# VectorE transposes the attention sums in blocks of 32 and DMA carries them to rows of tokens

## The diff under test

The job "out" is gone. VectorE transposes `acc` itself, each block of 32 x 32 by itself, into `sums_q`: a partition then holds a head (its 32-row block) and a token within 32, and the columns hold tile, quarter of a tile, and column. VectorE normalises from there into `att_q`, which lies over `parts_cos`. Once a batch 16 DMA copies for each kind of attention (one for each head and quarter, with runs of 32 columns) bring it to rows of tokens, `att_cos` (over `parts_rope`) and `att_causal`; for the second batch's causal attention it is 16 copies for each half. The heads then lie in another order, so `w_o` is loaded in 16 pieces and GpSimd adds the COS result in four operations a batch and no longer once an iteration. The bank of sums is 7, and the other seven form one pool from which steps and jobs take banks by an assumed time at which each comes free. Units and jobs stand at explicit places (step, and before or after the step's units), where a rule stood before. At the end the causal attention of the second batch is transposed after the fourth up-product of the first chunk and projected after the fifth, where it was transposed before the first and projected after the first. Blank lines of the diff are left out.

```diff
@@ the places of units and jobs @@
     return kind == CAUSAL and half == j // CT
-def unit_steps(iters):
-    at = []
-    for n in range(iters * UNITS_AN_ITERATION):
-        it, u = divmod(n, UNITS_AN_ITERATION)
-        last = it * STEPS + LAST_STEP[u]
-        step = last + (3 if on_diagonal(u) else 2)
-        if n:
-            step = max(step, at[-1] + (3 if UNITS[u][2] == 0 else 1))
-        at.append(step)
-    for n, (kind, half, j) in enumerate(UNITS * iters):
-        if kind == CAUSAL and j == half * CT + 2:
-            at[n] = at[n + 1]
-    return at
-UNIT_STEP = unit_steps(ITERS)
+UNIT_STEPS = (6, 7, 9, 11, 13, 16, 18, 20, 22, 22, 25, 26, 28, 30, 32, 34, 36, 39, 42, 42, 44, 44, 47, 49, 51, 53, 55, 55)
+UNIT_STEP = [it * STEPS + step for it in range(ITERS) for step in UNIT_STEPS]
 UNITS_AT = {}
...
     UNITS_AT.setdefault(_step, []).append(_n)
-END = UNIT_STEP[-1] + 1
+END = UNIT_STEP[-1]
 MAX_FILLS = [((4, 0, 512, False),), ((5, 0, 512, False),), ((6, 0, 512, False),), ((7, 0, 512, False),),
...
 MAX_JOBS = [(pair, fill) for fill in range(len(MAX_FILLS)) for pair in range(2)]
-EARLY = 10
 FIRST_JOBS = [("rope", 0, 0), ("rope", 0, 1)]
-EARLY_STEPS = (30, 32, 34, 36, 38, 40, 42, 44, 47, 49)
-MAX_STEPS = (8, 10, 12, 14, 16, 18, 20, 22)
+MAX_PLACES = ((-26, 0), (-25, 1), (-22, 0), (-21, 0), (-19, 1), (-16, 0), (-2, 1), (0, 0), (1, 1), (6, 1), (8, 0), (10, 0), (12, 0), (14, 0), (15, 1), (17, 0), (19, 0), (21, 1))
+NEG_MAX_PLACE = (25, 0)
+ROPE_PLACES, COS_PLACES = ((-13, 1), (-3, 0)), ((-5, 0), (25, 1))
 FIRST_MAX_STEPS = (6, 7, 8, 10, 11, 13, 14, 16, 17, 18, 19, 20, 21, 22, 23, 25, 26, 27)
+FIRST_NEG_MAX_PLACE, FIRST_ROPE_PLACES, FIRST_COS_PLACES = (29, 0), ((12, 0), (15, 0)), ((30, 0), (31, 1))
+EARLY, EARLY_STEPS = 10, (30, 32, 34, 36, 38, 40, 42, 44, 47, 49)
+def max_place(it, n):
+    if it == 0:
+        return FIRST_MAX_STEPS[n], 0
+    if it == 1 and n < EARLY:
+        return EARLY_STEPS[n] - STEPS, 0
+    step, place = MAX_PLACES[n]
+    return (max(step, n - EARLY), place) if it == 1 else (step, place)
 def jobs_of(it):
-    more = it < ITERS - 1
-    out = [(37, 0, ("out", it, 1)), (46, 0, ("out", it, 2))]
-    if it == 0:
-        out += [(step, 0, ("max", 0, n)) for n, step in enumerate(FIRST_MAX_STEPS)]
-        out += [(24, 0, ("out", 0, 0)), (29, 0, ("neg_max", 0, 0)), (12, 0, ("rope", 1, 0)), (15, 0, ("rope", 1, 1))]
-        out += [(step, 0, ("cos", 1, n)) for n, step in enumerate((28, 30))]
+    base = it * STEPS
+    out = []
+    out += [(base + step, place, ("max", it, n)) for n in range(len(MAX_JOBS)) for step, place in (max_place(it, n),)]
+    step, place = NEG_MAX_PLACE if it else FIRST_NEG_MAX_PLACE
+    out += [(base + step, place, ("neg_max", it, 0))]
+    if it < ITERS - 1:
+        for kind, places in (("rope", ROPE_PLACES if it else FIRST_ROPE_PLACES), ("cos", COS_PLACES if it else FIRST_COS_PLACES)):
+            out += [(base + step, place, (kind, it + 1, n)) for n, (step, place) in enumerate(places)]
     else:
-        out += [(step, 0, ("max", it, EARLY + n)) for n, step in enumerate(MAX_STEPS)]
-        out += [(24, 0, ("out", it - 1, 3)), (24, 0, ("out", it, 0)), (26, 0, ("neg_max", it, 0))]
-        if more:
-            out += [(3, 0, ("rope", it + 1, 0)), (4, 0, ("rope", it + 1, 1))]
-            out += [(step, 0, ("cos", it + 1, n)) for n, step in enumerate((26, 28))]
-    if not more:
-        out += [(3, 0, ("att", it, 0)), (4, 0, ("att", it, 1)), (28, 0, ("wo", it, 0)), (32, 0, ("wo", it, 1))]
-    if more:
-        out += [(step, 0, ("max", it + 1, n)) for n, step in enumerate(EARLY_STEPS)]
-    return sorted(out, key=lambda x: x[:2])
-JOBS = [(-1, 0, job) for job in FIRST_JOBS]
-for _it in range(ITERS):
-    JOBS += [(_it * STEPS + step, place, job) for step, place, job in jobs_of(_it)]
-JOBS += [(END, 0, ("out", ITERS - 1, 3))]
+        out += [(base + 3, 0, ("att", it, 0)), (base + 4, 0, ("att", it, 1)), (base + 28, 0, ("wo", it, 0)), (base + 32, 0, ("wo", it, 1))]
+    return out
+JOBS = [(min(step, END), place if step < END else 0, job) for it in range(ITERS) for step, place, job in jobs_of(it)]
+JOBS = [(-1, 0, job) for job in FIRST_JOBS] + sorted(JOBS, key=lambda x: (x[0], x[1], x[2][0] == "max", x[2]))
 JOBS_AT = {}
...
     JOBS_AT.setdefault((_step, _place), []).append(_n)
-SLOTS = ((0, 1), (2, 3))
-AUX_BANKS = (5, 6, 7)
+FREE_AT = {0: -9.0, 1: -9.0, 2: 0.3, 3: 0.3, 4: 1.5, 5: 1.5, 6: 1.5}
+SUMS_BANK = 7
+READ_AFTER = {"scores": (2.0, 2.0), "max": (1.2, 2.0)}
 SLOT, STEP_READ = [], []
...
 _exps, _fills = {}, {}
+def _later(pair):
+    return max(FREE_AT[bank] for bank in pair), -min(FREE_AT[bank] for bank in pair), pair
+def _take(at, kind):
+    after = READ_AFTER.get(kind, (1.3,))
+    if kind == "scores":
+        banks = min(((bank, bank + 1) for bank in range(6)), key=_later)
+    else:
+        banks = sorted(sorted(FREE_AT, key=lambda bank: (FREE_AT[bank], bank))[:len(after)])
+    for bank, steps in zip(banks, after):
+        FREE_AT[bank] = at + steps
+    return banks
 def _read(banks):
...
@@ -168,12 +175,8 @@
...
     FIRST_FILL.append(len(FILL_BANK))
-    for i in range(2 if kind == "max" else 1):
+    for bank in [2 + len(FILL_BANK)] if step < 0 else _take(step + place / 2, kind):
         m = len(FILL_BANK)
-        if step < 0:
-            bank = 2 + m
-        else:
-            bank = AUX_BANKS[(m - len(FIRST_JOBS)) % 3]
         FILL_READ.append(_read((bank,)))
...
@@ -181,10 +184,9 @@
...
     if 0 <= _n < ITERS * STEPS:
-        _step = _n % STEPS
-        SLOT.append(_step % 2)
-        STEP_READ.append(_read(SLOTS[SLOT[_n]]))
-        for _bank in SLOTS[SLOT[_n]]:
+        SLOT.append(_take(_n, "scores"))
+        STEP_READ.append(_read(SLOT[_n]))
+        for _bank in SLOT[_n]:
             _exps[_bank] = _n + 1
...
@@ -248,9 +250,8 @@
...
         neg_max_parts = sb("neg_max_parts", [P, P])
-        out_t = sb("out_t", [P, SEQ])
-        recip = sb("recip", [P, 2, CT, GROUP])
-        att_cos = sb("att_cos", [P, SEQ_TILES, GROUP * HD])
+        sums_q = sb("sums_q", [P, CT, GROUP, 32])
+        recip = sb("recip", [P, CT, GROUP])
         att_causal = sb("att_causal", [P, TILES, DIM])
...
@@ -259,6 +260,16 @@
...
         w_2 = parts_rope[:, 0:EXPERTS * HIDDEN].rearrange("p (e d) -> p e d", d=DIM)
+        att_q = [[parts_cos[:, b * SEQ_TILES * 4 * P:(b + 1) * SEQ_TILES * 4 * P].rearrange(
+            "p (t x) -> p t x", x=4 * P)[:, :, kind * P:(kind + 1) * P].rearrange("p t (q c) -> p t q c", q=4)
+            for kind in (COS, CAUSAL)] for b in range(BATCH)]
+        rope_size = SEQ_TILES * ROPE_HEADS * HALF_COLS
+        att_cos = [parts_rope[:, (b + 1) * rope_size - SEQ_TILES * DIM:(b + 1) * rope_size].rearrange(
+            "p (t c) -> p t c", c=DIM) for b in range(BATCH)]
         room = probs[:, :, :, :].rearrange("p a h s -> p (a h s)")
@@ -293,13 +304,13 @@
...
         ps = ctx.enter_context(nc.psum_tensor("ps", [P, 8, BANK], F32))
-        acc = ps[:, 4, :]
+        acc = ps[:, SUMS_BANK, :]
         def aux(fill):
...
         def slot(n):
-            return ps[:, SLOTS[SLOT[n]][0]:SLOTS[SLOT[n]][0] + 2, :]
+            return ps[:, SLOT[n][0]:SLOT[n][0] + 2, :]
         x_landed = [sem(f"x_landed{i}") for i in range(CHUNKS)]
...
@@ -353,6 +364,9 @@
...
         v_causal_padded = sem("v_causal_padded")
+        attention_normalised = sem("attention_normalised")
+        cos_by_token = [sem(f"cos_by_token{b}") for b in range(BATCH)]
+        causal_by_token = [sem(f"causal_by_token{i}") for i in range(3)]
         ffn_in_done = {n: sem("ffn_in_" + n) for n in (
...
@@ -413,7 +427,10 @@
...
             sp.dma_start(sin_t[:, :], sin_table).then_inc(tables_landed, 16)
-            sp.dma_start(w_o[:, :], wo).then_inc(rest_landed, 16)
+            for g in range(GROUPS):
+                for h in range(GROUP):
+                    to, of = (h * GROUPS + g) * HD, (g * GROUP + h) * HD
+                    sp.dma_start(w_o[to:to + HD, :], wo[of:of + HD, :]).then_inc(rest_landed, 16)
             sp.dma_start(w_gate[:, 0:EXPERTS], gate).then_inc(rest_landed, 16)
...
@@ -456,12 +473,27 @@
...
                 lay_out_queries(rope_laid[it % 2], q_causal_t[it % 2], parts_t["rope"])
+            def move_attention(signal, to, of, tiles):
+                for h in range(GROUP):
+                    for part in range(4):
+                        sp.dma_start(to[part * 32:(part + 1) * 32, tiles, h * 32:(h + 1) * 32],
+                                     of[h * 32:(h + 1) * 32, tiles, part, :]).then_inc(signal, 16)
+            def move_cosine(b):
+                sp.wait_ge(attention_normalised, 4 * GROUPS * (b + 1) - 2)
+                move_attention(cos_by_token[b], att_cos[b], att_q[b][COS], slice(0, SEQ_TILES))
             lay_out_rope(0)
...
                 if it == GROUPS:
+                    sp.wait_ge(attention_normalised, 4 * GROUPS)
```

(128 more changed lines are left out.)

## The program it belongs to

```python
xn = layernorm(x)
# branch 1: attention over all keys, 16 heads of 8, with normalised queries and keys
scores = g_scale * einsum('bhqd,bhkd->bhqk', l2norm(q), l2norm(k))
attn_out = softmax(scores) @ v
# branch 2: causal attention with rotary embedding, 16 query heads, 4 key/value heads,
# projected by wo, then a mixture of 4 experts (top 2, hidden size 384)
h = xn + causal_attention(rmsnorm(xn, g1)) @ wo
moe = sum over the top 2 experts of w[e] * (silu(f @ w1[e]) * (f @ w3[e])) @ w2[e],  f = rmsnorm(h, g2)
return x + attn_out + h + moe
```

## The kernel as it stood

| | us |
|---|---|
| time, median of 3 runs (lowest, highest) | 671.62 (668.32, 673.11) |
| span of the profiled execution | 666.6 |
| TensorE products busy | 623.5 (94%) |
| TensorE weight loads busy (they overlap products) | 289.1 (43%) |
| ScalarE busy | 463.4 (70%) |
| VectorE busy | 378.0 (57%) |
| GpSimd busy | 105.9 (16%) |

### Its profile

How to read it: one execution, slowest core, us unless ns; L and a number is a source line. 1 busy time by engine, 2 the same in 40 slices (tenths; PEclk the granted TensorE clock), 3 DMA queues, 4 the chain that set the end, 5 groups by cost and what they waited for, 6 DMA issues and landing times.

```text
span 666.6 us, 11655 instructions
## 1 busy us (share of the span) xinstructions
PE 623.5 (94%) x4222; PEld 289.1 (43%) x4222; DVE 378.0 (57%) x1094; ACT 463.4 (70%) x531; POOL 105.9 (16%) x257
## 2 busy tenths in 40 slices
PE   6879889999999999999999999999999899999996
PEld 5655333333333333333333333343333456565564
DVE  6798876476455636646564673655552366533433
ACT  1458767888898788889878888988988634422221
POOL 4486002102100310210021021022001310000000
PEclk8989999999999999999999999999999999999999
DMA  3003214113031220407223040221000000000000
GB/s 89 1 0 49 33 19 64 24 27 55 12 49 22 45 39 11 65 4 188 34 35 49 3 64 13 37 44 24 1 3 1 1 0 1 17 0 17 2 16 16
DMA packets 17527, 19.52 MB, mean 29 GB/s; under 512 B 6720, under 2 KB 14144, under 8 KB 17472
## 3 DMA queue, kind: packets, MB, share of 16 engines
q1 hardware_dynamic: 15072, 18.50, 15.6%
q10 hardware_dynamic: 2400, 0.30, 0.3%
HBM read 3.84 MB, written 1.05 MB: 7 GB/s over the span
## 4 chain that ended last, share of the span: by engine, by line
PE 75%; ACT 12%; DVE 8%; issue 3%; DMA 1%; SPq 0%; POOL 0%; ACTq 0%; DVEq 0%; POOLq 0%
PE ps L1354 26%; PE ps L1335 20%; ACT probs L726 10%; PE ps L1440 7%; PE ps L1425 5%; PE ps L1426 5%; PE ps L1265 4%; PE ps L1302 3%; PE ps L1288 1%; PE ps L1284 1%; DVE probs L1201 1%; DVE xn L825 1%; DVE masked_scores L887 1%; PE ps L1236 1%; DMA x_tok<-in_x 1%
## 5 line engine op out<-in xcount | busy, mean ns | idle before, releaser
L726 ACT ACTIVATE probs<-ps 128x1024 f32<-128x1024 f32 (+2 forms) x416 | 391.9, 991 | 74.0 <-PE ps L1335 71.9
L887 DVE CUSTOM_DVE_ANT_0 masked_scores<-ps,mask_q 128x384 bf16<-128x384 f32 (+3 forms) x256 | 111.7, 488 | 66.9 <-PE ps L1265 65.6
L1354 PE MATMUL ps<-probs,v_cos_pad 128*32 128x512 f32 x1024 | 136.4, 605 | 0.0
L1335 PE MATMUL ps<-q_cos_t,k_cos_t 64*128 64x512 f32 x512 | 122.7, 477 | 4.7 <-ACT probs L726 4.4
L601 POOL TENSOR_SCALAR_AFFINE_SELECT probs<-probs 128x512 f32<-128x512 f32 x64 | 40.4, 637 | 402.2 <-ACT probs L726 402.2
L1335 PEld LDWEIGHTS ps<-q_cos_t,k_cos_t 64*128 64x128 f32 x512 | 47.8, 183 | 122.8 <-ACT probs L726 84.0
L891 DVE TENSOR_REDUCE neg_piece<-ps 128x1 f32<-128x512 f32 x128 | 82.4, 686 | 31.6 <-PE ps L1265 31.0
L1335 PE MATMUL ps<-q_causal_t,k_causal_t 64*128 64x512 f32 (+3 forms) x384 | 72.5, 415 | 13.5 <-ACT probs L726 12.8
L775 ACT ACTIVATE probs<-ps 128x512 f32<-128x512 f32 x48 | 28.5, 596 | 79.3 <-PE ps L1426 71.7
L1354 PE MATMUL ps<-probs,v_causal_pad 128*32 128x512 f32 (+3 forms) x768 | 78.5, 496 | 0.3 <-POOL probs L601 0.3
L1335 PEld LDWEIGHTS ps<-q_causal_t,k_causal_t 64*128 64x128 f32 x384 | 32.9, 183 | 91.2 <-ACT probs L726 66.2
(11 more groups left out here) (153 smaller groups left out, 459.9 us busy)
## 6 DMA issues: line engine op xcount, KB each, us to landing
q_causal_t<-parts_t_rope SPq DMA_DIRECT2D x64, 64.0 KB
q_cos_t<-parts_t_cos SPq DMA_DIRECT2D x56, 64.0 KB
k_cos_t<-parts_t_cos SPq DMA_DIRECT2D x28, 64.0 KB
k_cos_t<-parts_t_cos SPq DMA_DIRECT2D x56, 32.0 KB
parts_cos<-in_w SPq DMA_DIRECT2D x2, 768.0 KB, 5.5
x_tok<-in_x SPq DMA_DIRECT2D x4, 256.0 KB, 4.4
k_causal_t<-parts_t_rope SPq DMA_DIRECT2D x16, 64.0 KB
k_causal_t<-parts_t_rope SPq DMA_DIRECT2D x32, 32.0 KB
```

Of the source, the lines that this page charges most:

```text
L726: act.activation(step_probs(n), step_scores(n), ACT.Exp).then_inc(probs_ready, 1)
L887: ins = dve.tensor_tensor_reduce(out=masked_scores[:, head % 2, at:at + keys], in0=scores, in1=mask_q[:, BANK - keys:BANK], scale=-1.0, sc ...
L1335: ins = pe.matmul(slot(n)[:, i, at:at + width], rounded(keys[:, j * P:(j + 1) * P]), rounded(queries[:, q0:q0 + width]), start=True, stop= ...
L1354: ins = pe.matmul(acc[32 * h:32 * h + 32, lo:], v, unit_probs(n)[:, h, lo:], start=j == 0, stop=True, skip_group_check=True)
```

## A guess before measuring

The prediction took TensorE to bound the middle of the kernel, down to ScalarE's floor. It summed 671.6 - 16 (transposes off TensorE) + 3 (waiting for copies at the end) = 658.6, and predicted 659 us, 645 to 674 in 8 of 10.

## Measured

Faster: a run takes 4.2% less time than it did.

| | before, us | after, us |
|---|---|---|
| time, median (lowest, highest) | 669.97 (666.82, 673.11), 4 runs | 640.66 (640.34, 643.31), 4 runs |
| ratio to before, 95% interval | | 0.9583 (0.9538 to 0.9629) |
| span of the profiled execution | 666.6 | 638.6 |
| last sums leave PSUM at | 523.26 | 493.80 |
| from there to the end of the span | 143.3 | 144.8 |

The account below looks back on a forecast made before the run.

Parts of the forecast that it names:

- What paces the middle: Attention, 320 to 380 us: TensorE, busy 57.90 of 60 us, sets the pace; work leaving it leaves the time almost one for one.
- The price of the transposes: Attention: 32 groups of four "out" transposes at 0.63 us leave TensorE, 20 us; four fifths, 16 us, counted as gain.
- the pool of seven banks should buy a little, and I count nothing for it: PSUM banks: sharing seven in one pool was expected to gain a little, entered in the sum as nothing.
- TensorE's full 60 us, from 320 to 380: Middle of the kernel: TensorE busy for 57.90 us at full clock, so taken as setting the pace.
- ScalarE's floor: Middle of the kernel: ScalarE, busy 51.01 of 60 us, limits what relieving TensorE can gain, some 7 us lower in 60.
- The end, 3 us of waiting for the copies: Last causal half: 16 DMA copies must land before TensorE transposes behind the fourth up-product; 3 us of waiting added.
- issue price of 0.65 us a copy: End: 20 layout copies took some 13 us, 0.65 us each, so 16 copies take 10.5 us.
- the landing some 15 us after the last sums: End: 16 copies at 10.5 us, with normalising and landing, take some 15 us.
- the 14 us to the up-product: End: the fourth up-product, 17 us after the last copy of sums before, comes after about 14 without the projection ahead.
- The strongest way to slower: Last batch's copies: 8192 short packets at 0.2 us need 102 us, TensorE waits some 60, time about 715; slower 0.14.

## Afterwards

### Why the prediction was right in direction and wrong in size

It forecast 659 us (645 to 674); 640.66 us were measured. The direction held; the gain was 29 us and not 12.6. Its main cause is what TensorE, which paces the attention, was spared: the transposes, worth near 16 us, and, by the pool of banks and the new places of the work together, some 13 us more. Six of the eight iterations fell from 57.1 to 52.1 us.

- **What paces the middle: right.** That TensorE sets the pace of the attention, and that work that leaves it there leaves the time almost one for one, was borne out: 19.8 us of transposes that feed nothing, put back on TensorE in the changed kernel, cost 17 us.
- **The price of the transposes, 16 of 20 us: right as a price, but not for this order.** With the transposes moved to VectorE and all else of the attention as before, the kernel took 661.4 us beside 668.08, only 7 us less. VectorE divided right after its transpose, ahead of the maxima of the scores, and so held up their bank, TensorE and then ScalarE, by 0.5 us twice an iteration. With the division one step later it took 653.75 us beside 669.5 (ratio 0.9773, 0.9698 to 0.9848): near the 16 us. The prediction looked at VectorE's load, which had room, and not at its order.
- **The step that failed: "the pool of seven banks should buy a little, and I count nothing for it", and no term for the places.** The pool lets scores and jobs take any bank that is free, where scores had two pairs and jobs three banks; the places are the steps at which the products of probabilities and values and the jobs stand. The main cause of the surplus over the 16 us is that the two work together. From the transposes alone, 661.4 us, to the whole change, 640.66 us, they bring 21 us: about 8 by the division's wait that costs nothing any more (661.4 to 653.75, timed on two chips; an iteration goes from 56.0 to 55.0), and some 13 beyond that (653.75 to 640.66), if the two add up so. Alone each brings none of it: the pool with the old places took 664.77 us, the new places with the old two pairs of banks 672.1 us. At full clock an iteration takes 56.0 us with neither, 55.8 to 56.3 with the pool, 56.9 to 57.2 (one of 55.7) with the places, and 52.1 with both. Together they let TensorE write several scores ahead of a heavy stretch; ScalarE's idle time for scores fell from 71.9 us before to 47.2 after, and was 78.6 with the new places on two pairs and 68.7 with the pool at the old places.
- **TensorE's full 60 us, from 320 to 380, taken as work that shrinks only with what leaves it: missed with the same step.** Its busy time for a product fell from 0.132 us (57.90 us, 439 products) to 0.125 (58.81 us, 469 products), so it did more in the same full time. With the pool or the places alone it stayed at 0.130 to 0.133.
- **ScalarE's floor "some 7 us lower in 60": right as a bound, not used.** The windows showed 51 of 60 us busy, so 9 us in 60 of ScalarE idle, and the waits had most of them as 158 gaps of 0.46 us on average ahead of an exponential (71.9 us by 158). How much of them an order and banks could take was not priced. After, ScalarE is busy for 55 to 56 us in 60.
- **The end, 3 us of waiting for the copies: wrong, it was none.** The issue price of 0.65 us a copy was right (0.64), and so was the landing some 15 us after the last sums (near 509.0 against 493.80). Too short were the 14 us to the up-product, a product of the experts, that stands ahead of the transposes: it came 16.5 us after the sums, at 510.34, and TensorE first loads a landed block at 511.6. Without the projection ahead of it 1.8 us were saved and not 3, and a lower clock took 1.2 of them back: from 497 to 500 us the granted clock was 0.50, and the first pair of up-products took 1.91 us, a later one 1.02. The end as a whole is 1.5 us longer, by these 1.2 us and by 0.9 for the last eight transposes, which before ran at 525.84 while TensorE waited for VectorE and now stand among full work; some 0.6 come back behind them (worked out from the starts of the up-products).
- **The strongest way to slower, 0.2 us for each short packet: not borne out.** They took 0.012 us each, and the issuing, not the engines, paced them. The 0.2 us were a mean over 530 packets that carried 1.06 MB, 2.0 KB each; the 7872 packets after carry 0.92 MB, 0.12 KB each. By bytes the two prices agree: 1.06 MB held the engines for 107 us in all, 0.92 MB for 95.

The Trainium skill, "Perfetto Trace Analysis", section "Optimization Strategy", says that a gap repeating on the engine that should be full can mean too little PSUM for the next tile. This case's trace agrees by half: TensorE's scores waited 42 times, 17.1 us in all, for an exponential that still held their banks. The same seven banks shared in one pool, at the old places, brought this to 28 times and 9.9 us, but took nothing off the time (664.77 us against 661.4) until the order of the work changed too.

### What to carry to other kernels

Price a piece of work on the pacing engine by its duration, but then follow the order of the engine that takes it over: whatever stands behind the new work there, and holds a buffer, comes later. Buffers and places are one choice: a pool lets the producer run ahead only if the order puts its products ahead of the heavy stretches, and such an order on fixed pairs of buffers is worse than the old one (672.1 us against 661.4). An engine that is busy for 58 of 60 us is not at its floor: here the busy time of a product fell from 0.132 to 0.125 us. When the engine that follows the pacing one is itself 85% busy (51 of 60 us), look for its short gaps; their sum, 72 us here, bounds what a better order can give.

### What the runs showed of the hardware that was not expected

- A copy of 128 runs of 128 bytes within SBUF costs the issuing engine 0.60 us and its packets 0.012 us each, spread over 16 engines; 32 of them took 20.59 us to issue, while the 16 DMA engines were 17% busy. The Trainium skill, "DMA: Bandwidth & Descriptors", section "Issuing engines are not separate DMA queues", calls the time to initiate a DMA usually small beside the DMA itself. Here the 0.60 us stand against some 0.1 us of the 16 engines' time (an estimate, 128 packets of 0.012 us on 16 engines) and 1.9 us to the landing, and the issuing set the pace; the measurement decides.
- VectorE's transpose of [128, 512] in blocks of 32 from PSUM takes 0.716 us in fp32, against 0.688 for a plain copy; the prediction had taken the two as equal.
- From 493.8 to 496.9 us after, TensorE was busy for 0.63 of 3.1 us; from 497 to 500 the granted clock was 0.50, the lower of its levels of 1.2 and 2.4 GHz, though it was busy for 2.91 of 3 us there, and its pair of products took 1.91 us at 498 us and 1.02 at 500.89. Before, at the same stage, TensorE was busy for 5.17 of 6.7 us from 523.3 on, and the clock was 1.00.
